# Transposes ahead of the value products in each attention slot of a fused graph layer

**Profile.** How to read it: one execution, slowest core, us unless ns; L and a number is a source line. 1 busy time by engine, 2 the same in 40 slices (tenths; PEclk the granted TensorE clock), 3 DMA queues, 4 the chain that set the end, 5 groups by cost and what they waited for, 6 DMA issues and landing times. The chain is left out here.

```text
span 2527.0 us, 56366 instructions
## 1 busy us (share of the span) xinstructions
PE 2258.8 (89%) x21512; PEld 1866.0 (74%) x21512; DVE 1716.7 (68%) x3776; ACT 1384.8 (55%) x2627; POOL 912.8 (36%) x1100
## 2 busy tenths in 40 slices
PE   3799988999799997999979999799997999979997
PEld 3577976778677886778867788677885769857796
DVE  5687557865588655886558865688556876658753
ACT  3686237853388433884248832587335873358732
POOL 1342163412544125341344313443144331534215
PEclk9899998999899998999989999899998999989999
DMA  7322232122311224212241122412124221141210
GB/s 244 105 58 109 63 82 90 46 109 72 111 52 54 101 72 118 58 41 101 74 118 58 39 101 76 128 45 73 74 69 129 60 108 51 47 138 46 107 51 19
DMA packets 181010, 208.33 MB, mean 82 GB/s; under 512 B 13529, under 2 KB 149474, under 8 KB 178402
## 3 DMA queue, kind: packets, MB, share of 16 engines
q1 hardware_dynamic: 180706, 204.29, 26.2%
HBM read 148.66 MB, written 30.41 MB: 71 GB/s over the span
## 5 line engine op out<-in xcount | busy, mean ns | idle before, releaser
L1179 DVE CUSTOM_DVE_ANT_0 psum<-psum,bias 128x1024 f32<-128x1024 f32 x512 | 629.4, 1231 | 282.2 <-PE psum L1279 280.2
L1085 ACT ACTIVATE prob<-psum,negmax 128x1024 f32<-128x1024 f32 x512 | 570.1, 1113 | 102.9 <-DVE negmax L1179 101.6
L1288 PE MATMUL psum<-ident,prob 128*128 128x128 f32 x4096 | 567.2, 282 | 6.3 <-DVE pt L1206 2.4
L1288 PEld LDWEIGHTS psum<-ident,prob 128*128 128x128 f32 x4096 | 450.3, 143 | 114.7 <-issue 113.2
L1096 ACT ACTIVATE pt<-psum 128x512 f32<-128x512 f32 x640 | 369.2, 596 | 216.7 <-PE psum L1288 216.3
L1279 PE MATMUL psum<-late_or_stacks 96*128 96x512 f32 x1024 | 376.2, 451 | 110.9 <-DMA late_or_stacks<-q_parts 95.2
L1301 PE MATMUL psum<-pt,vtok 128*32 128x128 f32 x8192 | 328.2, 278 | 27.6 <-ACT pt L1096 15.2
L1301 PEld LDWEIGHTS psum<-pt,vtok 128*32 128x32 f32 x8192 | 195.1, 109 | 205.5 <-issue 185.7
L438 ACT ACTIVATE tmp<-psum,cols 128x256 f32<-128x256 f32 (+1 forms) x384 | 196.4, 525 | 242.6 <-PE psum L459 114.0
L1206 DVE COPY pt<-psum 128x512 f32<-128x512 f32 x384 | 263.8, 687 | 10.2 <-PE psum L1288 10.2
L381 POOL TENSOR_SCALAR bias<-adj_i 128x1024 f32<-128x1024 int32 x64 | 234.4, 3663 | 62.1 <-DMA adj_i<-in_adj 31.7
(11 more groups left out here) (133 smaller groups left out, 4643.7 us busy)
## 6 DMA issues: line engine op xcount, KB each, us to landing
late_or_stacks<-late_weights SPq DMA_DIRECT2D x16, 2560.0 KB, 12.9
adj_i<-in_adj SPq DMA_DIRECT2D x64, 512.0 KB, 4.0
adj_i<-in_adj_t SPq DMA_DIRECT2D x64, 512.0 KB, 4.2
late_or_stacks<-qk_parts SPq DMA_DIRECT2D x192, 128.0 KB, 2.4
late_or_stacks<-q_parts SPq DMA_DIRECT2D x192, 128.0 KB, 2.6
q_parts<-qk_parts SPq DMA_DIRECT2D x32, 512.0 KB, 4.0
xin<-in_x SPq DMA_DIRECT2D x8, 1024.0 KB, 5.4
out_y<-x SPq DMA_DIRECT2D x64, 128.0 KB, 1.7
```

Source lines behind the costliest of these rows:

```text
L1085: act.activation(prob[:, s % 2, :], p.room(("s", s)), ACT.Exp, bias=negmax[:, s:s + 1], scale=-1.0, accum_out=rowsum[:, s:s + 1]).then_inc ...
L1179: dve.tensor_tensor_reduce(p.room(("s", s)), p.room(("s", s)), bias[:, t % 2, :], -1.0, BIG, ALU.add, ALU.min, negmax[:, s:s + 1]).then_in ...
L1288: ins = pe.transpose(p.room(("t", s, i))[:, k * P:(k + 1) * P], prob[:, s % 2, (4 * i + k) * P:(4 * i + k + 1) * P], ident[:, :])
```

**Old kernel.**

| what | before |
|---|---|
| time, median of 3 runs | 2529.81 us |
| time of the profiled execution | 2528.91 us |
| its span in the trace | 2527.0 us |
| TensorE matmul busy | 2258.8 us (89%) |
| VectorE busy | 1716.7 us (68%) |
| ScalarE busy | 1384.8 us (55%) |
| GpSimd busy | 912.8 us (36%) |
| mean granted TensorE clock | 0.969 of full speed |

**Reference program.**

```python
q = (nx @ wq + bq).reshape(b, s, H, HD).transpose(0, 2, 1, 3)   # b=8, s=1024, d=256, H=8, HD=32
k = (nx @ wk + bk).reshape(b, s, H, HD).transpose(0, 2, 1, 3)
v = (nx @ wv + bv).reshape(b, s, H, HD).transpose(0, 2, 1, 3)
bias = jnp.where(adj_matrix > 0, 0.1 * edge_attr_matrix * adjf, -jnp.inf)[:, None]
scores = jnp.einsum('bhqd,bhkd->bhqk', q, k) / np.sqrt(HD) + bias
attn = jax.nn.softmax(scores, axis=-1)
out = jnp.einsum('bhqk,bhkd->bhqd', attn, v)
```

**Patch.** In TensorE's loop the transposes of slot s come ahead of the value products of that slot, directly behind the scores of slot s+2. In VectorE's loop the scaling of a finished group of outputs (every fourth slot) comes behind the copy of T0 and not ahead of it.

```diff
@@ VectorE @@
                         if s + 2 < SLOTS:
                             score(s + 2)
-                        if s % 4 == 3 and 7 <= s < SLOTS + 4:
-                            out_scaled((s - 7) // 4)
                         if s < SLOTS and s % HEADS not in BY_SCALAR:
...
                             dve.tensor_copy(pt[:, u % 2, h, 0:4, :].rearrange("p k q -> p (k q)"),
                                             p.room(("t", s, 0))).then_inc(p.free_sem(("t", s, 0)), 1)
+                        if s % 4 == 3 and 7 <= s < SLOTS + 4:
+                            out_scaled((s - 7) // 4)
@@ TensorE @@
                         if s + 2 < SLOTS:
                             scores(s + 2)
+                        if s < SLOTS:
+                            turn_probs(s)
                         if 4 <= s < SLOTS + 4:
                             attend(s // 4 - 1, s % 4)
-                        if s < SLOTS:
-                            turn_probs(s)
```

**Effect.** Slower: a run takes 1.6% more time than it did.

The changed kernel took 2571.93 us (median of 4 runs, 2571.72 to 2573.15) against 2530.88 us for the kernel before in the same runs: a ratio of 1.0162 with a 95% interval of 1.0144 to 1.018, so 41 us slower. The span of its profiled execution is 2570.0 us, that of before 2527.0 us, both at a mean granted clock of 0.969.

The account below looks back on a forecast made before the run. The prediction took TensorE as the limit where the change acts, busy 19.61 of 20 us. It summed 2530 + 28 + 5, less some 3 us of waits, to 2560 us, with 2520 to 2588 eight times in ten.

Parts of the forecast that it names:

- The edge squares: 28 us more stall: Transposes behind VectorE's edge squares, six times a batch: about 0.7 us of stall in place of 0.12, 0.6 x 48 = 28 us.
- ScalarE gets the transposes earlier, but it is not the limit, so this brings nothing: ScalarE's side of the attention: earlier transposes were claimed to gain no time, as ScalarE is not the limit.
- The waits ahead of the value products: 3 us to be gained: Today's waits of TensorE ahead of the value products: some 3 us were taken off the forecast time.
- Ordinary slots: 5 us lost: Slots without an edge square: T0 comes free just in time for the transposes, costing some 5 us over the 512 slots.
- the tie costs 0 to 0.03 us: Ordinary slots: transposes want to start about when VectorE's copy frees T0, costing 0 to 0.03 us each.
- about the same pauses: TensorE in each slot: the tile shape still changes twice, so the same work and about the same pauses, nothing removed.
- The forecast's case for a gain: Value products pause less after short transposes, and earlier copies save 0.03 to 0.05 us in each of 512 slots: about 2510 us.

**Why the prediction was right, and where its terms were off.**

A slot is one head of one tile of 128 queries: TensorE computes scores for a later slot, transposes the probabilities of its own into two PSUM units, T0 and T1, and adds a quarter of the value products of an earlier group. VectorE empties T0 in six slots of eight, ScalarE in the two others, and ScalarE always empties T1.

**The main cause.** In the new order the transposes of a slot stand directly behind the scores and reach T0 before VectorE has emptied it. The value products used to fill that time. Where VectorE squares an edge tile between two copies (48 times in the program), the transposes started 1.29 us behind the scores' load, 0.15 us after the end of the copy. With the squares cut to 64 of 1024 columns the new order lost 38.1 us of its time and the old one 8.7, so 29.4 of the 41 us are this stall (from the intervals of the ratios, an estimate, 6 us either way).

**The forecast.** 2560 us was forecast, 2571.9 measured, within the range of 2520 to 2588 and on the side that was called likely.

**The edge squares: 28 us more stall.** Right in place and cause, and nearly in size. The forecast reckoned 0.58 us more at each of 48 squares. The trace has 34 us in those slots (0.71 each), the cuts in the two orders 29.4 us. Two small things were missed at the square that was read: the copy there ends at 165.09 + 0.69 = 165.78 us and not at 165.69, and the 0.147 us from a copy's end to the first transpose that it releases were left out.

**"ScalarE gets the transposes earlier, but it is not the limit, so this brings nothing."** This step missed. In one slot of eight (s % 8 = 4) the value products of a new group waited in the old order for ScalarE's copy of T1: they started 0.145 us behind its end and 1.02 us behind the scores, where other slots have 0.64. With the transposes ahead of the value products that copy is done 1.4 us early, and the wait is gone. VectorE's half of the change has no part in it: alone it took 2531.1 us against 2531.3, and the value products still started 1.02 us behind the scores.

**The waits ahead of the value products: 3 us to be gained.** Mis-sized, for the same reason: these slots gained 13.9 us net. Slot 8 gained another 3.1; there too the value products had waited, and for what is left open. The idle time ahead of the value products in the matmul row before, 15.2 us for ScalarE's copy and 12.3 for VectorE's, is 27.5 us in the program; 3 us is about what one of the eight batches has.

**Ordinary slots: 5 us lost.** Mis-sized the other way. The slots without a square, the moments or the wait of slot 4 lost 4.6 us (s % 8 = 3) and 8.2 us (the others), less the 3.1 of slot 8: 9.7 us. Two costs were hidden in "the tie costs 0 to 0.03 us" and "about the same pauses":

- The release by VectorE's copy is not a tie but the rule. In five slots of eight (2, 3, 4, 6 and 7) the first transpose starts 0.147 us after the copy's end, 300 times in all; in the old order that is so 71 times, behind an edge square, behind the moments and at the start of a batch. The loop that it closes, read from the fixed orders of the engines, is copy, transposes, value products, scores, VectorE's score, copy, over two slots. With the squares cut, halving the copy took some 18 us from the new order and 4 from the old.
- Without any wait a slot of the new order takes 2.110 us from score matmul to score matmul (0.568 to the transposes, 0.968 to the value products, 0.574 to the next scores), one of the old order 2.065 (0.641 to the value products, 0.575 to the transposes, 0.849 to the next scores). So the step "the same work and about the same pauses" failed by 0.045 us. Most of the old order's ordinary slots took 2.084 us, as in slots 3 and 7 of eight the scores started 0.143 us behind the end of ScalarE's exponential, which hid part of the difference. The forecast's case for a gain, that the value products pause less behind the transposes, held for the pause, 0.17 us in place of 0.36. But eight transposes directly behind the scores took 1.03 us of weight loads in place of 0.86, so nothing was left of it.

The Trainium skill says in "TensorEngine Tiling (Array Packing)", Key Properties, that a change of the tiling mode drains TensorE. The trace fits that: in slots without a wait there are pauses only into and out of the 32-column value products, 0.17 us from transposes to value products and 0.20 us from these to scores in the new order, 0.36 us from scores to value products and 0.20 us on to transposes in the old one. A pause row does not give the cost of the change by itself, as the loads of the piece before take up part of it.

**Work of VectorE that is not an edge square.** Left out of the forecast: the moments of x1 in slot 40 stall the transposes of slot 42 in the same manner, 6.0 us in eight batches; and the end of the attention, from slot 61 on, takes 4.3 us more. Halving the copy brought the second to 2.3 us and the first only to 4.6. That the rest of both has the cause named here is argued from the trace; no run took the moments away.

The sum of what the trace shows is 35.0 + 6.0 - 13.9 + 4.6 - 3.1 + 8.2 + 4.3 = 41.1 us, so nothing large is unaccounted for. The 35.0 are the 34 us behind the squares and 1.0 us in the one slot of that kind that has no square. The forecast of 30 us came as close as it did partly by luck, by errors that cancel: the gain in slots 4 alone was taken 11 us too small, and the losses, with the 3.1 us of slot 8 set against them, some 22 us too small.

**What could not be had.** Taking the wait away by copying T0 ahead of the score gave 2558.1 us, 14 us back of 41: the score comes later, and the scores' weight loads then waited 116.7 us for the exponential, against 23.8. VectorE's order is tight on both sides here. TensorE's half of the change with VectorE's old order was not run, so it is not shown that the two halves simply add up.

**What to carry to other kernels.**

When two pieces of work on a full engine change places, the pieces may add up to nearly the same, here to 2.110 us for 2.065; look at what the piece in between was covering, here the emptying of a PSUM bank by another engine. Find that engine's irregular work (a square once in eight slots) and count it there, slot by slot, and not by the mean busy share: VectorE was busy 67% of the span and held TensorE up all the same. A wait that two copies may end must be put down to the copy that ends last, by its end time, before one of them is moved: here VectorE's copy was moved, ScalarE's was the one, and nothing was gained.

**What the runs showed of the hardware that was not expected.**

The same three pieces of matmul work in another cyclic order, with nothing waiting on another engine, took 2.110 us for 2.065 a slot. Transposes straight behind the scores took 1.03 us for eight weight loads, and 0.85 to 0.86 us where they came after the value products or after a wait.

The first transpose started 0.147 us after the recorded end of the VectorE copy that released it, the same in 300 cases of the changed kernel (0.146 to 0.151). Behind ScalarE's copy of T1 the value products started 0.143 to 0.145 us after the recorded end. In these traces such a steady distance told a release from a start that only happened to be near, also where the list of waits names "issue" or another engine: in the kernel with cut squares 303 transposes stood at that distance, and halving the copy took 18 us away.
